# Four graph layers on one core: the last attention's plan of slots dealt anew

## What was changed

Only the last attention's steps are moved. Exponentials are dealt in three pieces of four heads, not four of three. The row sums are inverted a slot sooner. Turned h stands at slots 3, 7, 11, 15 and the output projection at 13, 1, 5, 9. The statistics of the norm are those of quad j+2, taken in pass j at slots 3, 7, 11, 13 and closed at slot 14 (on DVE and POOL), and the norm is applied at slots 1, 5, 9, 13. The ring of x has six quads, not four. The load of x is issued ahead of the store. The weights `load` go from 15, 15, 9, 10 to 15, 2, 24, 7. The first quad's statistics are taken ahead of the slots of pass -1.

```diff
+    ..., h_lo=[10, 12, 14, 16], ahead=0, stats=[2, 2, 3, 3], eps=4, apply=[6, 7, 8, 9])
...
-LAYER3_PLAN = dict(ATTENTION_PLAN, exp=[2, 6, 10, 14], exp_pieces=4, halve=[1, 5, 9, 13], halve_on=[3, 7, 11, 15],
-                   invert=[6, 10, 14, 18], scale=[6, 10, 14, 18], turn=[7, 11, 15, 19], pt=[7, 11, 15, 19],
-                   values=[9, 13, 17, 21], o=[10, 14, 18, 22], out=[14, 18, 22, 26], y=[15, 19, 23, 27],
-                   load=[15, 15, 9, 10])
+LAYER3_PLAN = dict(ATTENTION_PLAN, exp=[2, 6, 10, 14], halve=[1, 5, 9, 13], halve_on=[3, 7, 11, 15],
+                   invert=[5, 9, 13, 17], scale=[6, 10, 14, 18], turn=[7, 11, 15, 19], pt=[7, 11, 15, 19],
+                   values=[9, 13, 17, 21], o=[10, 14, 18, 22], out=[13, 17, 21, 25], y=[14, 18, 22, 26],
+                   h=[3, 7, 11, 15], h_lo=[4, 8, 12, 16], ahead=1, stats=[3, 7, 11, 13], eps=14, apply=[1, 5, 9, 13],
+                   load=[15, 2, 24, 7])
...
+               ring_quads=RING if masked else RING + 2)
...
+    def normed(j):
+        return j + 1 + PLAN["ahead"]
...
-            ph.store_x(sp, j - 2, par)
-            ph.load_x(sp, j + 2, par)
+            if PLAN["ahead"]:
+                ph.load_x(sp, j + 2, par)
+                ph.store_x(sp, j - 2, par)
...
+            if PLAN["ahead"] and isinstance(j, int) and j == -1:
+                for g in range(G):
+                    ph.norm_stats(dve, 0, 0, g)
+                ph.norm_eps(dve, 0)
...
-                    ph.norm_stats(dve, j + 1, 1 - par, g)
+                    ph.norm_stats(dve, normed(j), normed(par) % 2, g)
                 if n == PLAN["eps"]:
-                    ph.norm_eps(dve, j + 1)
+                    ph.norm_eps(dve, normed(j))
...
+            if PLAN["ahead"] and isinstance(j, int) and j == -1:
+                ph.norm_rstd(pool, 0)
             for n in range(SLOTS):
                 if n == PLAN["eps"]:
-                    ph.norm_rstd(pool, j + 1)
+                    ph.norm_rstd(pool, normed(j))
```

More of the change, by code:

```diff
@@ L65 @@
     turn=[6, 10, 14, 18], pt=[6, 10, 14, 18], values=[8, 12, 16, 20], o=[9, 13, 17, 21],
-    h=[9, 11, 13, 15], h_lo=[10, 12, 14, 16], stats=[2, 2, 3, 3], eps=4, apply=[6, 7, 8, 9])
+    h=[9, 11, 13, 15], h_lo=[10, 12, 14, 16], ahead=0, stats=[2, 2, 3, 3], eps=4, apply=[6, 7, 8, 9])
 LAYER0_PLAN = dict(ATTENTION_PLAN, halve=[6, 10, 14, 18], invert=[10, 14, 18, 22], turn_back=[10, 14, 18, 22],
                    divide=[11, 15, 19, 23], add=[12, 16, 20, 24], bias=7, load=[13, 24, 9, 29])
-LAYER3_PLAN = dict(ATTENTION_PLAN, exp=[2, 6, 10, 14], exp_pieces=4, halve=[1, 5, 9, 13], halve_on=[3, 7, 11, 15],
-                   invert=[6, 10, 14, 18], scale=[6, 10, 14, 18], turn=[7, 11, 15, 19], pt=[7, 11, 15, 19],
-                   values=[9, 13, 17, 21], o=[10, 14, 18, 22], out=[14, 18, 22, 26], y=[15, 19, 23, 27],
-                   load=[15, 15, 9, 10])
+LAYER3_PLAN = dict(ATTENTION_PLAN, exp=[2, 6, 10, 14], halve=[1, 5, 9, 13], halve_on=[3, 7, 11, 15],
[3 more added lines that the diff above has]
+                   load=[15, 2, 24, 7])
 def due_in(n, slots):
@@ L506, in attention_phase @@
     PIECES = TILES * C
-    ph = Phase(nc, ctx, name, quads, consts, x_in, x_out, adj, weights, m0, first, 3 if masked else 4)
+    ph = Phase(nc, ctx, name, quads, consts, x_in, x_out, adj, weights, m0, first, 3 if masked else 4,
+               ring_quads=RING if masked else RING + 2)
     ph.TILES = TILES
@@ L623, in iteration @@
                 sp.dma_start(ph.adj[par][:], quad_of(adj, j)).then_inc(ph.adj_landed[par], 16)
-            ph.store_x(sp, j - 2, par)
-            ph.load_x(sp, j + 2, par)
+            if PLAN["ahead"]:
+                ph.load_x(sp, j + 2, par)
+                ph.store_x(sp, j - 2, par)
+            else:
+                ph.store_x(sp, j - 2, par)
+                ph.load_x(sp, j + 2, par)
             ph.load_next(sp, j)
```

## The computation

```python
h = jnp.maximum(_layernorm(x, axis=-1), 0.0)
x = x + _L3_gnn_ref(h, adj, Wq, Wk, Wv, bv, Wo, bo)

def _L3_gnn_ref(x, encoding_bias, Wq, Wk, Wv, bv, Wo, bo):
    q, k = split_heads(x @ Wq.T), split_heads(x @ Wk.T)
    v = split_heads(x @ Wv.T + bv)
    a = einsum('bnhd,bmhd->bhnm', q, k) * SCALE + encoding_bias[:, None]
    pad_mask = jnp.all(a == 0, axis=-1)
    a = jnp.where(pad_mask[..., None], -jnp.inf, a)
    a = jnp.nan_to_num(softmax(a))
    o = einsum('bhnm,bmhd->bnhd', a, v).reshape(B, N, HIDDEN)
    return o @ Wo.T + bo
```

## Where the time went without the edit

| | us |
|---|---|
| time, median of 3 runs (2889.75 to 2893.85) | 2890.28 |
| the profiled execution's own time | 2891.34 |
| its span | 2889.6 |
| PE busy in it | 2611.2 (90%) |
| DVE, ACT, POOL busy | 2162.0, 1577.3, 1516.6 |
| stretch 2450 to 2550 of the last attention: PE, DVE, ACT, POOL busy | 87.59, 76.98, 65.01, 66.40 |
| granted PE clock in that stretch (1 is full speed) | 1.00 |
| in one pass there, DVE's chain from L123 to L390 (2519.35 to 2520.20) | 0.85 |
| mean of DVE's output add, L950 | 0.548 |

### One profiled run, no edit

The page is one execution under the profiler, slowest core; times in us unless marked ns, Lnnn a source line. Parts: engine busy times, 40 slices in busy tenths (PEclk is TensorE's granted clock), DMA queues, the critical chain, the costliest instruction groups (busy, mean ns, idle before and its releaser), DMA issues. The chain is left out here.

```text
span 2889.6 us, 61662 instructions
## 1 busy us (share of the span) xinstructions
PE 2611.2 (90%) x19392; PEld 2248.1 (78%) x19392; DVE 2162.0 (75%) x4930; ACT 1577.3 (55%) x4413; POOL 1516.6 (52%) x1789
## 2 busy tenths in 40 slices
PE   7999999879999987999994999999588888888896
PEld 6888888758888866999884988888467677776675
DVE  5888878757888874777776688787657777777776
ACT  5888887744455442445443334344256666666665
POOL 2666666733344340545544245444446666666665
PEclk9999999979999988999997999999789999999999
DMA  2111111121221213232232121212110101010100
GB/s 94 52 51 51 51 51 51 54 90 42 75 76 51 82 46 107 73 109 85 97 126 97 36 76 51 76 51 67 56 59 27 51 25 51 25 51 25 51 17 34
DMA packets 146992, 176.14 MB, mean 61 GB/s; under 512 B 5825, under 2 KB 146881, under 8 KB 146881
## 3 DMA queue, kind: packets, MB, share of 16 engines
q1 hardware_dynamic: 146880, 174.74, 18.4%
HBM read 111.81 MB, written 62.91 MB: 60 GB/s over the span
## 5 line engine op out<-in xcount | busy, mean ns | idle before, releaser
L779 ACT ACTIVATE l_sc<-l_sc,l_nm 128x128 f32<-128x128 f32 x1536 | 536.3, 392 | 47.3 <-POOL l_fold L1027 41.1
L477 PE MATMUL l_ps_proj<-w_hi,l_hT_hi 128*128 128x384 f32 x960 | 365.6, 381 | 10.6 <-DVE l_lin L1830 8.0
L1027 POOL TENSOR_TENSOR l_fold<-l_fold 128x384 f32<-128x384 f32 (+4 forms) x704 | 344.9, 490 | 51.6 <-issue 1.4
L1027 POOL TENSOR_TENSOR l_fold<-l_sc 128x768 f32<-128x768 f32 x128 | 236.2, 1845 | 209.0 <-DVE l_rc L888 110.3
L479 PE MATMUL l_ps_proj<-w_hi,l_hT_lo 128*128 128x384 f32 x960 | 324.2, 338 | 0.0
L478 PE MATMUL l_ps_proj<-w_lo,l_hT_hi 128*128 128x384 f32 x960 | 324.1, 338 | 0.0
L686 PE MATMUL l_ps_r<-ident,l_sc 128*128 128x128 f32 x1536 | 208.5, 282 | 74.6 <-DVE l_sc L908 36.5
L686 PEld LDWEIGHTS l_ps_r<-ident,l_sc 128*128 128x128 f32 x1536 | 174.6, 144 | 107.4 <-issue 53.2
L468 PE MATMUL l_ps_proj<-l_hT_hi,w_hi 128*128 128x512 f32 x576 | 248.5, 431 | 9.7 <-DVE l_hT_lo L453 7.6
L470 PE MATMUL l_ps_proj<-l_hT_hi,w_lo 128*128 128x512 f32 x576 | 228.9, 397 | 0.0
L469 PE MATMUL l_ps_proj<-l_hT_lo,w_hi 128*128 128x512 f32 x576 | 227.9, 396 | 0.0
(11 more groups left out here) (282 smaller groups left out, 7850.8 us busy)
## 6 DMA issues: line engine op xcount, KB each, us to landing
l_x<-mid SPq DMA_DIRECT2D x32, 768.0 KB, 4.6
mid<-l_x SPq DMA_DIRECT2D x30, 768.0 KB, 3.9
l_x<-in_x_dram SPq DMA_DIRECT2D x16, 768.0 KB, 4.7
l_adj<-in_adj_dram SPq DMA_DIRECT2D x48, 256.0 KB, 4.5
l1a_x<-mid SPq DMA_DIRECT2D x16, 768.0 KB, 7.0
l1b_x<-mid SPq DMA_DIRECT2D x16, 768.0 KB, 6.7
h_mid<-l1a_cs SPq DMA_DIRECT2D x15, 768.0 KB, 4.6
mid<-l1b_x SPq DMA_DIRECT2D x15, 768.0 KB, 7.9
```

The costliest lines, as they stand in the source:

```text
L477: mm(out, hi, self.w_hi[m][:, c, :], start=(c == 0), stop=False)
L779: last = nc.scalar.activation(sc[g % 2][:, i, c, :], sc[g % 2][:, i, c, :], ACT.Exp, bias=nm[g % 2][:, i, c:c + 1], **row_sum)
L1027: nc.gpsimd.tensor_tensor(out, wide[:, :, :, 0:n], wide[:, :, :, n:2 * n], ALU.add).then_inc(folded, 1)
```

## On the chip

The kernel now needs 1.0% more time.

The changed kernel takes 2921.38 us (median of 4 runs, 2920.59 to 2923.12) against 2891.95 us for the kernel before, timed beside it: the ratio is 1.0103, with a 95% interval of 1.0085 to 1.0120. It is slower by 29 us. Its profiled execution has a span of 2920.0 us.

The account below looks back on a forecast made before the run. PE sets the time in the middle of the last attention. 4.7 us freed less a 3 to 3.5 us stall leaves 1.5 us a pass, 24 us over 16 passes, less about 2 at the start: 2868 us, range 2826 to 2894.

Parts of the forecast that it names:

- The waits that the change takes away: Last attention, PE: of about 5.7 us of named waits in each pass, 4.7 us come free, 2.7 from bank ps_t.
- The new wait on POOL: Slot 14: the power, waiting for DVE's statistics, stands ahead of POOL's scaling and stalls PE 3 to 3.5 us each pass.
- The clock behind that wait: PE after the stall in each pass: the prediction named no clock loss and gave it no time.
- The one microsecond of other waits that it kept: PE in each pass of the last attention: 1 us of the 5.7 us of named waits was kept as remaining.
- The start: Start of the last attention: DVE waits for the second quad before the first is split, costing about 2 us.
- The tail: End of the last attention: the prediction had no term for it and gave it no time.
- The rival named in the prediction: Slot-14 stall grows to 5.5 us as DVE's output add waits for PE, delaying next sums: about 2902 us; slower 0.18.

## Afterwards

### Why the prediction was wrong

The main cause of the slowdown is the place of one small step. The power for the norm's reciprocal deviation stands on POOL in slot 14, ahead of POOL's scaling of the probabilities, and waits for statistics that the vector engine closes late; the matrix engine stands still for 3.65 us in each pass for that scaling, and its granted clock falls to half at the end of the wait. With POOL taking the power behind the scaling, and nothing else altered, the kernel went from 2921 to 2863 us, and a pass (four graphs; a tenth of the time from the row maxima of graph 9 to those of graph 49) from 49.1 to 44.7 us.

The prediction had this wait in its sum, and of nearly the right length. What failed are the terms around it: what follows a wait of that length was put at nothing, and the other waits that stay, the start and the tail were put too low. The prediction was 2868 us, 22 below the 2890 of the kernel before; measured were 2921 us, against 2892 for the kernel before timed beside it. It wanted a pass 1.5 us shorter, and a pass became 1.2 us longer, 47.92 to 49.14; over the 13 passes that have the long wait that is an estimated 35 of the 53 us missed. The start has about 4 of the rest, the tail 11, and 3 stand outside the change. The steps, which overlap in part:

- **The waits that the change takes away.** It said that 4.7 us of the 5.7 us of waits in each pass come free. The kind was right and the size too high: the waits on the bank shared by turned h and outputs, 23 us in the 400 us from 2400 to 2800, are gone, and with the power moved behind the scaling a pass is 3.2 us shorter than before the change. With DVE's scaling also put back ahead of the output add it is 4.0 us shorter.
- **The new wait on POOL.** It said that the power in front of the scaling would cost PE 3 to 3.5 us a pass. That was the right mechanism, and 3.65 us were measured. The closeness is partly luck: the sum took POOL's scaling at 2.2 us where it ran 1.47, left out an add of v on DVE in between (0.55), and set a slot or so of PE's work, about 3 us, against the chain, where the stall came out only 1.9 us shorter than the chain (5.54 us from the start of DVE's scaling to the end of POOL's).
- **The clock behind that wait, put at nothing.** This and the next step failed most: this one for an estimated 22 us, 1.7 in each of 13 passes, the next for 25 us, as run. What was left out is what follows a wait of that length: the granted clock was 1.00 up to 2518 us, 0.50 from 2520 to 2522, and six turnings took 1.54 us instead of 0.84. With 30 turnings of the identity put into the wait, the clock stayed at 1.00 and a pass took 47.4 us instead of 49.1. In the kernel before no wait of PE in the middle of this attention was longer than 1.5 us and the clock was 1.00, so the rows that the prediction used did not show this cost. The tail of the same trace did:

```profile
2850.54 2.79 PE L686 MATMUL l_ps_r<-ident,l_sc 128*128 128x128 f32 x12 [2.97 <-DVE l_sc L908]
```

  Twelve turnings take 2.79 us behind a wait of 2.97, with the clock at 0.50 from 2850 to 2853, and 1.47 us at 2418. Another wait of 2.97 us, ten us earlier, left the clock at 1.00, so such a wait does not bring it down every time. The Trainium skill tells of the same pattern in "TensorE: Matmul & The Clock Gate", section "HAM oscillation — how this bites in real kernels": a wait that returns in every turn of a loop throttles the array every time; the trace agrees, with 0.95 of the clock from 2400 to 2800.
- **The one microsecond of other waits that it kept.** This failed by size, and with the tail below it is what DVE's order cost. The waits other than the long one came to 20.6 us in the 400 us from 2400 to 2800, 2.5 us a pass. Most are for DVE's scaling, which the prediction took at its old 0.96 us. The change puts the output add ahead of it on DVE. POOL, which starts as soon as the sums are inverted, now starts first in three slots of four, and DVE's scaling takes 1.33 to 1.96 us there. With DVE's scaling put back ahead of the add, and nothing else altered, it took 0.95 us again, the waits for it fell from 12.9 to 1.9 us in those 400, and the kernel took 2896 us, 25 less.
- **The start.** It allowed 2 us, for DVE waiting for the second quad before the first is split. The first projection came 7.1 us after the first power before, 12.9 us after it now: 5.8 us more. DVE's timeline of the first pass names it, first of the kernel before, then of the kernel after:

```profile
2098.30 0.56 DVE L453 SCALAR_TENSOR_TENSOR l_hT_lo<-l_ps_t,l_hT_hi 128x384 fp32r<-128x384 f32 x1 [4.30 <-ACT l_hT_hi L445]
```

```profile
2105.38 0.56 DVE L382 BATCH_NORM_STATS2 l_st<-l_x 128x6 f32<-128x384 f32 x1 [8.09 <-DMA l_x<-mid]
2105.85 0.54 DVE L454 SCALAR_TENSOR_TENSOR l_hT_lo<-l_ps_t,l_hT_hi 128x384 fp32r<-128x384 f32 x1
```

  The statistics of the second quad now stand ahead of the first quad's low half, and DVE waits 8.1 us for the DMA that brings it; the first low half comes 4.2 us after the first power before and 8.5 us now. So the mechanism was right and the size was not. This is read from the trace; it was not run by itself.
- **The tail was not costed at all.** From the row maxima of graph 57 to the end the kernel before took 93.3 us, the changed one 104.4. PE has no projections left there between an output and the next turning, so DVE's order is felt in full: with DVE's scaling ahead of the add the same stretch took 94.7 us.
- **Outside the change.** 3.3 us of the difference between the two traces stand there before the last attention starts, from an open cause that no sum over the plan could hold.

The rival named in the prediction, that the stall grows to 5.5 us because DVE's output add waits for PE ahead of the chain and the delay passes into the next graph's sums, gave the right side, and its stall of 5.5 us is close to what the wait and its clock come to, 3.65 and 1.7 us. Its reason was another. In the slot with the power, DVE's add began at 2513.14 without a wait for PE, and the delay did not pass into the next graph's sums: at the next turning in the trace they are folded 5 us before DVE starts to invert them (2522.19 and 2527.3), and POOL waits 0.72 us for the inverse, as it does elsewhere.

### What to carry to other kernels

When a step is moved on an in-order engine, look at what stands right behind it in the same slot: a step with slack of a whole pass, put ahead of one that the busiest engine needs at once, hands its own wait to that engine. A wait of PE that returns in every pass should be priced with the half clock that may follow it; here that was 1.7 us, nearly half as much again as the 3.65 us of the wait. And where two engines scale two halves of one tile at the same moment, which of them starts first decides which one is slow, so let the half that is needed first start first.

### What the runs showed of the hardware

DVE and POOL do not share their way to SBUF evenly here: the one that starts first runs at its own speed, and the other takes on the rest of the first one's time. DVE's timeline of the changed kernel and POOL's at the same moment:

```profile
2502.02 0.56 DVE L960 TENSOR_TENSOR l_x<-l_ps_t,l_x 128x384 f32 x1
2502.49 1.85 DVE L918 TENSOR_TENSOR l_sc<-l_sc,l_rc 128x768 f32<-128x768 f32 x1
```

```profile
2502.06 1.47 POOL L1048 TENSOR_TENSOR l_sc<-l_sc,l_rc 128x768 f32<-128x768 f32 x1 [0.71 <-DVE l_rc L910]
```

POOL starts 0.43 us ahead and ends at 2503.53; DVE's ends at 2504.34, which is its own 0.96 us behind POOL's end to within 0.15 us. The same pair in a kernel that differs only in that DVE takes its scaling ahead of the output add:

```profile
2520.40 0.96 DVE L918 TENSOR_TENSOR l_sc<-l_sc,l_rc 128x768 f32<-128x768 f32 x1
```

```profile
2520.44 2.25 POOL L1048 TENSOR_TENSOR l_sc<-l_sc,l_rc 128x768 f32<-128x768 f32 x1 [0.71 <-DVE l_rc L910]
```

DVE starts 0.04 us ahead and takes 0.96 us; POOL takes 2.25 us, which is 1.47 and DVE's remaining 0.92 within 0.14 us. In slot 14 of the changed kernel, where the two do not meet, they take 0.95 and 1.47 us. The Trainium skill has this in "SBUF — State Buffer", section "Who interferes with whom": a vector instruction with two inputs in SBUF contends with a GpSimd instruction that reads SBUF, the port pair that the two share is an exclusive lock, and it is the order of issue that decides who is blocked. Both traces agree, with the times above.

The kernel before has more of the same. From DVE's timeline, and POOL's:

```profile
2521.77 0.93 DVE L890 TENSOR_SCALAR l_pad<-l_nm 128x12 f32<-128x12 f32 x1
2522.74 1.77 DVE L892 SCALAR_TENSOR_TENSOR l_pad<-l_totals,l_pad 128x12 f32<-128x12 f32 x1
```

```profile
2521.66 1.01 POOL L1066 TENSOR_TENSOR l_x<-l_x,l_bo_rows 128x384 f32 x1
2522.63 1.84 POOL L1027 TENSOR_TENSOR l_fold<-l_sc 128x768 f32<-128x768 f32 x1
```

Two DVE instructions on 12 columns, of 0.16 and 0.17 us elsewhere, last until the POOL instruction beside each has ended (2522.67 and 2524.47), 2.4 us more in all. That is likely a large part of the one long wait of 1.5 us per pass on DVE that the prediction put down to the burst of statistics: POOL's power, which had waited for those statistics, stands right ahead of the add and the fold and so had put them in DVE's way. It is read from the trace, and no run here takes it apart from the burst itself.
